# Storing the experts' second weight matrix as two chunks of 128 rows instead of two of 96

## The chip, the cores and the metric

The kernel runs on one core of a Trainium2 chip. The time is the device time of one execution in microseconds (us). Three runs of the kernel before gave 954.74, 946.64 and 956.92 us, with a median of 954.74. All rows shown come from one profiled execution of 954.72 us, whose span from first to last instruction is 952.8 us.

## The reference, cut to what matters

Four blocks follow each other on 1024 tokens of width 256, each a layer norm, a block and a residual sum: latent attention, a mixture of experts, rotary attention, and the same mixture of experts again. The mixture is

```
logits = x @ gate_w.T;  probs = softmax(logits);  weights, sel = top_k(probs, 4)       # 60 experts
for each expert e:                                                                     # I = 176
    gu = x @ w13[e].T                       # w13[e]: 352 x 256
    h  = silu(gu[:, :176]) * gu[:, 176:]
    out += cw[:, e, None] * (h @ w2[e].T)   # w2[e]: 256 x 176
out += sigmoid(x @ shared_gate_w.T) * shared_expert(x)
```

Everything is float32. The contraction of `h @ w2[e].T` is over 176, which is more than the 128 rows that one matmul can contract, so it is cut into two chunks.

## The kernel before, in words

The four blocks run one after the other; each expert block (`experts`, run twice, called phase 1 and phase 2 here) has a first part (layer norm, gate, routing lists, shared expert's first matmuls) and a second part, the expert steps.

Tokens are sorted by expert into slots of 32 rows. A **step** takes four slots (lanes), each with its own expert, so that four 32-column matmuls run beside each other on TensorE. There are 47 steps, handled in pairs (24 in each phase). Lane 0 reads its expert's weights where they landed; for the three other lanes the weights are first copied to a `lane` tile, two by VectorE (L1566 for w13, L1575 for w2) and one by ScalarE (L1491, L1499).

Weights come from HBM by the SP queue. For each expert there are two transfers: w13 (L948, 128 rows of 2,816 B, 352 KB) and w2 (L949, 96 rows of 2,048 B, 192 KB), both into entry `(r + 1) % 16` of a ring of 16 experts. The first 16 experts are issued in the first part (from 294 us in phase 1), without a wait. From then on SP does, for every further expert r (44 of them), `load_expert(r)`, which waits until the last step that used the entry has done its down matmuls, and then `confirm_expert(r - 4)`, which waits for the landing of both transfers of expert r - 4 and raises `w_ready` (L954). VectorE and ScalarE wait for `w_ready` before they copy a step's weights (`near_up`, `far_up`). Four experts are thus in flight.

POOL gathers each step's 128 token rows (L958, 1 KB each) and scatters its 128 result rows (L1355) by indirect transfers; these share the DMA engines with the weights.

TensorE, in each pair: transposes of the next pair's tokens (L1390, `xg` 128x128), transposes of the last pair's `h` (L1426), gate and up matmuls (L1408 and L1413, 352 columns) and down matmuls of two steps before (L1439 and L1444, 256 columns). `h` is `silu(gate) * up` with 176 columns filled (L1584) of `2 * IC`; the rest is set to zero once by POOL (L1350). The transposed `h`, `hTs` (L1515), and the w2 tiles have IC partitions: the two chunks take rows 0 to IC-1 and IC to 2*IC-1 of the contraction, with zero rows at the end.

After the last step of a phase the scattered rows are read back with eight transfers of 128 rows of 4 KB (`w<-y_rows`, L1339) and summed. The loads at the start of the kernel (attention weights, shared expert and others) are transfers of 128 rows too.

Of the kernel before, what the change touches and what calls it, by code (L numbers as in the profile page):

```python
# [32 lines left out]
NOPE, ROPE, VD, KVR = 128, 64, 128, 64  # L33
HD = D // HEADS
EXPERTS, TOP, INTER = 60, 4, 176
IC = 96
SHARED_CHUNKS = 6
SLOT = 32
LANES = P // SLOT
# [848 lines left out]
def experts(nc, g, a, tag, before, run, out):  # L888

    with ExitStack() as ctx:  # L890
        def sb(name, shape, dt=F32):
            return ctx.enter_context(nc.sbuf_tensor(name + tag, shape, dt))
# [18 lines left out]
        w13 = sb("w13", [P, RING, DC, 2 * INTER])  # L911
        w2 = sb("w2", [IC, RING, 2, D])
        x_gathered = g["x_gathered"]
# [355 lines left out]
        with ExitStack() as inner:  # L1269
# [9 lines left out]
            lane13 = sb("lane13", [P, LANE_DEPTH, COPIED, DC, 2 * INTER])  # L1279
            lane2 = sb("lane2", [IC, LANE_DEPTH, COPIED, 2, D])  # L1280
            act_g = sb("act_g", [P, 2, INTER])
            h = sb("h", [P, 2, 2 * IC])
            hT = sb("hTs", [IC, 2, 2, P])
            y = sb("y", [P, YD, D])
# [13 lines left out]
            def steps_of(p):  # L1298

                return range(2 * p, min(2 * p + 2, STEPS))  # L1300
# [23 lines left out]
            with nc.Block() as block:  # L1324
# [45 lines left out]
                def _(pe):  # L1370
# [48 lines left out]
                    def turn_h(p):  # L1419
# [3 lines left out]
                        for s, k in enumerate(steps_of(p)):  # L1423
                            for c in range(2):
                                col = (s * 2 + c) * P
                                last = pe.transpose(TH[0:IC, col:col + P], h[:, s, c * IC:(c + 1) * IC], g["ident"][:, :])  # L1426
                        last.then_inc(h_turned, 1)
# [53 lines left out]
                def _(act):  # L1481
# [28 lines left out]
                    def copy_h(p):  # L1510
                        act.wait_ge(h_turned, pairs_before + p + 1)
                        if p >= 1:
                            act.wait_ge(down_done, through(p - 1) - before_this)
                        n = len(steps_of(p))
                        act.activation(hT[:, 0:n, :, :], TH[0:IC, 0:n * 2 * P].rearrange("p (s c n) -> p s c n", s=n, c=2),  # L1515
                                       ACT.Copy).then_inc(hT_done, 1)
# [185 lines left out]
```

## Time and profile before

| | us |
|---|---|
| median of three runs | 954.74 |
| the profiled execution | 954.72 |
| its span | 952.8 |
| TensorE busy (matmuls) | 810.1 |
| VectorE busy | 558.8 |
| ScalarE busy | 419.7 |
| GpSimd busy | 395.8 |
| expert steps, phase 1 (first `h` transpose of the first pair to that of the last full pair) | 347.4 to 488.4 |
| the same, phase 2 | 775.3 to 915.3 |

Busy times are sums over the span, and matmul ends are modelled, so an engine's busy share over all 950 us says little about a stage. For a stage one reads the windows (busy time of each engine, granted clock, share of the DMA engines' time and the bytes moved in that stretch) and the waits in it.

### The profile page before, as it was taken

Reading aid. Unit: us, or ns where it says so; the run is one execution under the profiler, and the core shown is the slowest. Engines: PE = TensorE matmul, PEld = TensorE weight load, DVE = VectorE, ACT = ScalarE, POOL = GpSimd, SP = SyncE. Lnnn points to the kernel's source line nnn. Section 1 sums busy time; section 2 is a strip of 40 time slices with the busy share of each in tenths; the row PEclk is TensorE's granted clock in tenths of the full one; section 3 lists DMA queues with packets and bytes.
Section 4 is the critical chain, followed back from the end, with each engine's and each line's share of the span. In section 5 each row is a group of like instructions: output and inputs, shape, how many; then the busy total and the mean of one; then the engine's idle time right before and its main releaser. Section 6 shows DMA issues by size and latency. Waiting matters only on the chain. (4 is left out here: it accounts for less than half of the span.)

```text
span 952.8 us, 22100 instructions
## 1 busy us (share of the span) xinstructions
PE 810.1 (85%) x6384; PEld 501.6 (53%) x6384; DVE 558.8 (59%) x1388; ACT 419.7 (44%) x1086; POOL 395.8 (42%) x405
## 2 busy tenths in 40 slices
PE   4889999999698699977993699999698799978993
PEld 4556566666454354433453467777554454433452
DVE  3355455546378267756746476676568267665735
ACT  2354344444222147756650345455222147665740
POOL 1032232222212437765630456556312547765720
PEclk9999999999889989999897799999879999998997
DMA  8400000000105929999304000000105929999305
GB/s 319 182 2 0 1 0 0 0 1 1 45 0 155 247 79 294 303 293 294 102 8 177 0 2 0 0 0 2 35 10 149 255 89 302 294 298 291 95 2 221
DMA packets 49089, 108.31 MB, mean 114 GB/s; under 512 B 9740, under 2 KB 14794, under 8 KB 48480
## 3 DMA queue, kind: packets, MB, share of 16 engines
q1 hardware_dynamic: 39968, 90.31, 31.3%
q0 software_dynamic: 9024, 16.82, 6.3%
q8 instruction: 47, 0.77, 0.3%
q14 instruction: 50, 0.41, 0.1%
HBM read 99.47 MB, written 15.47 MB: 121 GB/s over the span
## 5 line engine op out<-in xcount | busy, mean ns | idle before, releaser
L690 POOL TENSOR_TENSOR prob<-prob,rinv 128x512 f32<-128x512 f32 (+1 forms) x128 | 105.3, 826 | 188.8 <-DVE rinv L834 188.3
L1355 POOL DMA_INDIRECT y_rows<-y,dest x94 | 103.1, 1097 | 102.5 <-ACT y L1523 83.7
L1408 PE MATMUL banks<-w,xgT 128*32 x376 | 134.6, 482 | 2.5 <-DVE lane L1566 2.0
L1413 PE MATMUL banks<-lane,xgT 128*32 128x352 f32 x1128 | 136.1, 483 | 0.0
L630 ACT ACTIVATE prob<-S,nmax 128x128 f32<-128x128 f32 (+1 forms) x256 | 104.9, 418 | 53.1 <-DVE nmax L828 52.4
L1566 DVE COPY lane<-w 128x704 f32 x188 | 93.5, 537 | 58.7 <-SPq L954 42.8
L459 PE MATMUL S<-kT,qT 128*128 (+2 forms) x512 | 119.9, 344 | 6.1 <-ACT qT L609 4.5
L958 POOL DMA_INDIRECT xg<-xn_rows,ids x94 | 107.4, 1143 | 41.4 <-issue 25.0
L1491 ACT ACTIVATE lane<-w 128x704 f32 x94 | 74.3, 791 | 65.2 <-SPq L954 38.6
L1444 PE MATMUL banks<-lane,hTs 96*32 96x256 f32 x1128 | 102.2, 391 | 0.0
L1439 PE MATMUL banks<-w,hTs 96*32 x376 | 100.3, 391 | 0.0
L843 DVE COPY probT<-T 128x512 f32<-128x512 f32 (+1 forms) x128 | 70.3, 551 | 46.9 <-PE T L479 46.5
L1079 PE MATMUL banks<-xnT,w_se_up 128*128 128x512 f32 x192 | 92.3, 635 | 0.0
L828 DVE TENSOR_REDUCE nmax<-S 128x2 f32<-128x512 f32 (+1 forms) x128 | 71.2, 556 | 32.0 <-PE S L460 30.9
L459 PEld LDWEIGHTS S<-kT,qT 128*128 128x128 f32 x512 | 77.3, 191 | 16.9 <-issue 4.1
L1056 POOL TENSOR_TENSOR shT<-sg,up 128x512 f32<-128x512 f32 x24 | 30.3, 1269 | 105.6 <-ACT up L1146 105.6
L1575 DVE COPY lane<-w 96x512 f32 x188 | 71.4, 419 | 0.0
L479 PE MATMUL T<-ident,prob 128*128 128x128 f32 x384 | 64.6, 278 | 5.9 <-POOL prob L690 3.2
L1439 PEld LDWEIGHTS banks<-w,hTs 96*32 96x32 f32 x376 | 42.3, 113 | 50.3 <-issue 34.6
L1408 PEld LDWEIGHTS banks<-w,xgT 128*32 128x32 f32 x376 | 35.2, 112 | 62.8 <-issue 62.6
L1079 PEld LDWEIGHTS banks<-xnT,w_se_up 128*128 128x128 f32 x192 | 38.4, 206 | 43.8 <-issue 43.4
L479 PEld LDWEIGHTS T<-ident,prob 128*128 128x128 f32 x384 | 43.7, 141 | 33.0 <-issue 22.8
(188 smaller groups left out, 1440.8 us busy)
## 6 DMA issues: line engine op xcount, KB each, us to landing
w<-w_dram SPq DMA_DIRECT2D x120, 352.0 KB
w<-w_dram SPq DMA_DIRECT2D x120, 192.0 KB
w<-y_rows SPq DMA_DIRECT2D x16, 512.0 KB, 7.5
w_wq_nopeT<-wq_nopeT_dram SPq DMA_DIRECT2D x1, 2048.0 KB, 8.3
w_wo_a<-wo_a_dram SPq DMA_DIRECT2D x1, 2048.0 KB, 15.0
xn_rows<-xn SPq DMA_DIRECT2D x2, 1024.0 KB, 4.4
w_se_up<-se_up_dram SPq DMA_DIRECT2D x1, 1536.0 KB, 19.1
xg<-xn_rows,ids POOLq DMA_INDIRECT x94
```

What stands on the lines that cost most here:

```text
L459: pe.matmul(to, qT[:, i, h, :], k_slice(b, i, h // 8), start=True, stop=True)
L479: last = pe.transpose(T[use.bank][:, at:at + P], prob[:, p % 4, j, kb * P:(kb + 1) * P], g["ident"][:, :])
L630: last = act.activation(prob[:, p % 4, j, 0:w], S[p % 4][:, j * 256:j * 256 + w], ACT.Exp, bias=nmax[:, i, h:h + 1], scale=1.0, accum_out= ...
L690: pool.tensor_tensor(prob[:, p % 4, :, 0:w], prob[:, p % 4, :, 0:w], rinv[:, i, 2 * p:2 * p + 2].unsqueeze(2).broadcast_to([P, 2, w]), ALU ...
L958: pool.indirect_dma_start(xg[:, k % STEP_DEPTH, :], None, g["xn_dram"], bass.IndirectOffsetOnAxis(ap=ids[:, k:k + 1].bitcast(U32), axis=0) ...
L1079: last = pe.matmul(bank[up_bank(n) + s][:, :], g["se_up"][:, c, col:col + P], g["xnT"][:, c, half * 512:(half + 1) * 512], start=(c == 0), ...
L1355: pool.indirect_dma_start(g["y_dram"], bass.IndirectOffsetOnAxis(ap=dest[:, k:k + 1].bitcast(U32), axis=0), y[:, k % YD, :], None, bounds_ ...
L1408: pe.matmul(G[p % 2][0:SLOT, s, 0:2 * INTER], xgT[:, p % 2, s, c, 0:SLOT], w13[:, bass.ds(at[k], 1), c, :].rearrange("p a n -> p (a n)"), ...
L1413: last = pe.matmul(G[p % 2][rows, s, 0:2 * INTER], xgT[:, p % 2, s, c, rows], lane13[:, k % LANE_DEPTH, lane - 1, c, :], start=(c == 0), s ...
L1439: pe.matmul(Y[s][0:SLOT, 0:D], hT[:, s, c, 0:SLOT], w2[:, bass.ds(at[k], 1), c, :].rearrange("p a n -> p (a n)"), start=(c == 0), stop=(c ...
L1444: last = pe.matmul(Y[s][rows, 0:D], hT[:, s, c, rows], lane2[:, k % LANE_DEPTH, lane - 1, c, :], start=(c == 0), stop=(c == 1), tile_posit ...
L1566: last = dve.tensor_copy(lane13[:, k % LANE_DEPTH, n, :, :], w13[:, bass.ds(e, 1), :, :].rearrange("p a c n -> p (a c) n"))
```

## The change

One constant is changed, the number of rows of a w2 chunk:

```diff
-IC = 96
+IC = 128
```

With it, w2 lies in DRAM as 60 x 128 x 2 x 256 instead of 60 x 96 x 2 x 256 (the host pads it with zeros). Each w2 transfer has 128 rows of 2,048 B, 256 KB. The tiles `w2`, `lane2` and `hTs` have 128 partitions, and `h` has 256 columns for each step, of which 176 are filled. The `h` transposes give 128 rows, and the down matmuls contract 128 rows in each chunk: 128 and 48 rows carry data, where before it were 96 and 80. No instruction is added, removed or moved on any engine; the instructions of L949, L1350, L1426, L1439, L1444, L1499, L1515 and L1575 have other shapes.

## Rows read from the trace of the kernel before

**Rows 1.** Windows: stretch, busy time of five engines, PEclk, DMA share, GB/s.

```profile
10.00:34.00 24.00, 19.36 (x125) 16.97 (x126) 8.57 (x27) 6.57 (x11) 4.29 (x4) 1.00 1.02 416
...
304.00:324.00 20.00, 20.00 (x83) 11.83 (x82) 8.39 (x15) 4.34 (x8) 6.21 (x6) 0.98 1.06 262
...
405.00:455.00 50.00, 39.68 (x460) 18.81 (x456) 29.04 (x66) 28.82 (x54) 30.11 (x28) 0.90 1.04 292
511.00:517.00 6.00, 0.00 (x0) 0.00 (x0) 5.93 (x16) 0.00 (x0) 0.00 (x0) 0.68 1.02 414
734.00:756.00 22.00, 22.00 (x87) 12.60 (x85) 8.53 (x16) 4.34 (x8) 7.79 (x7) 0.98 1.05 270
...
835.00:885.00 50.00, 41.73 (x490) 19.82 (x492) 29.04 (x67) 29.19 (x54) 30.45 (x28) 0.90 1.03 291
```

**Rows 2.** Waits in 405 to 460 us, then in 808 to 890 us.

```profile
DVE lane L1566 <- SPq L954: 19.4, 7, 4.0
...
DVE lane L1566 <- SPq L954: 22.4, 10, 3.9
```

**Rows 3.** Line L1426, two stretches of phase 1, then two of phase 2.

```profile
L1426 PE MATMUL banks<-ident,h x4: 272/273/312, 347.4 to 347.8; 128*96 128x128 f32 x4
...
L1426 PE MATMUL banks<-ident,h x6: 272/273/312, 488.4 to 497.4; 128*96 128x128 f32 x6
...
L1426 PE MATMUL banks<-ident,h x4: 272/272/315, 775.3 to 775.7; 128*96 128x128 f32 x4
...
L1426 PE MATMUL banks<-ident,h x4: 272/273/314, 915.3 to 915.7; 128*96 128x128 f32 x4
```

**Rows 4.** Steps of the last chain, phase 2: start us, us, what.

```profile
909.76 0.66 PE banks L1426 x4
...
915.30 0.64 PE banks L1426 x4
```

**Rows 5.** Timeline of PE, 400 to 430 us: start, us, instruction, idle before.

```profile
412.40 0.60 PE L1426 MATMUL banks<-ident,h 128*96 128x128 f32 x4
```

**Rows 6.** Page, parts 3 and 6: packets, MB, share; issues, count, KB each.

```profile
q0 software_dynamic: 9024, 16.82, 6.3%
...
w<-w_dram SPq DMA_DIRECT2D x120, 352.0 KB
w<-w_dram SPq DMA_DIRECT2D x120, 192.0 KB
```

**Rows 7.** Timeline of SP, phase 1: first and last refill of the ring.

```profile
350.53 0.34 SPq L948 DMA_DIRECT2D w<-w_dram  x1
...
453.24 0.33 SPq L948 DMA_DIRECT2D w<-w_dram  x1
```

**Rows 8.** Instruction groups by shape: count, busy us, mean ns, idle before.

```profile
L1408 PE MATMUL banks<-w,xgT 128*32 x376 | 134.6, 482 | 2.5 <-DVE lane L1566 2.0 <-issue 0.3
...
L1439 PE MATMUL banks<-w,hTs 96*32 x376 | 100.3, 391 | 0.0
L1566 DVE COPY lane<-w 128x704 f32 x188 | 93.5, 537 | 58.7 <-SPq L954 42.8 <-issue 14.9
...
L1575 DVE COPY lane<-w 96x512 f32 x188 | 71.4, 419 | 0.0
...
L1515 ACT ACTIVATE hTs<-banks 96x512 f32<-96x512 f32 x46 | 27.3, 593 | 30.7 <-PE banks L1426 29.8 <-issue 0.9
...
L1390 PEld LDWEIGHTS banks<-ident,xg 128*128 128x128 f32 x188 | 20.4, 144 | 43.8 <-issue 43.6
L1426 PEld LDWEIGHTS banks<-ident,h 128*96 128x96 f32 x188 | 19.6, 129 | 28.8 <-DVE h L1584 28.2
...
L1146 ACT ACTIVATE up<-banks 128x512 f32<-128x512 f32 x24 | 14.2, 592 | 0.0
```

**Rows 9.** Timeline of all engines at the start of phase 1's steps.

```profile
333.50 0.42 POOL L1350 MEMSET h<- 128x384 f32 x1 [2.22 <-POOLq L1038]
...
334.89 0.69 DVE L1555 COPY xgT<-banks 128x512 f32<-128x512 f32 x1 [14.71 <-PE banks L1390]
```

## The prediction

> **What bounds the kernel now.** I read the page first, then the windows, the waits, and one repeating instruction. The windows [rows 1] show the transfers: in the second half of the expert steps of either phase (405 to 455 us, 835 to 885 us) the DMA engines' share is 1.04 and 1.03, that is, all of their time, while TensorE is busy for 39.68 and 41.73 us of 50. The waits of the same stretches [rows 2] name what is late: VectorE waits 19.4 us and 22.4 us for SP's word (L954) that an expert's weights have landed, which is nearly all of its 42.8 us in the whole span (line L1566 of [rows 8]). The `h` transposes (L1426) come once in a pair of steps, so their distance is the time of a pair. Late in phase 2, when all weights are there, it is 915.30 - 909.76 = 5.54 us [rows 4]: that is what the steps cost when no transfer holds them. From the first to the last full pair there are 22 such distances: 488.4 - 347.4 = 141.0 us in phase 1, 915.3 - 775.3 = 140.0 us in phase 2 [rows 3], against 22 x 5.54 = 121.9. So late data costs 19.1 + 18.1 = 37.2 us. Up to 412.40 us [rows 5] 11 pairs took 65.0 us instead of 60.9: 4.1 us of phase 1's loss comes before any weights are late. If phase 2 has as much, 29 us are due to weights.
>
> The supply can be checked against this. A refill of the ring was issued at 350.53 us and the 44th at 453.24 [rows 7]: 102.71 / 43 = 2.39 us for each expert. An expert is 352 + 192 KB = 557 KB (thousand bytes), and the gathers and scatters moved 16.82 MB for 120 experts, 140 KB each [rows 6]. 697 KB at the window's 292 GB/s is 2.39 us, as issued. TensorE at its own pace takes 60 experts in 23.5 pairs, an expert in 2.17 us, and would need 697 / 2.17 = 321 GB/s. The expert steps are short of transfer rate by 9%.
>
> **The change part by part.** No instruction moves; the shapes do.
>
> *Bytes.* Each w2 transfer grows from 192 to 256 KB, by 65.5 thousand bytes. For the 44 refills of a phase that is 2.88 MB, and an expert with its gathers is 763 KB. The 16 experts loaded ahead add 1.05 MB, 4.0 us at 262 GB/s [rows 1]; I cost this at nothing, since the steps use these experts in turn and the last of the sixteen is wanted after most of 30 us of steps. With that cover gone it would be 4 us in each phase.
>
> *The rate.* This decides, and no row shows a w2 transfer of 128 rows, so I bound it. Lower end: the rate stays at 292 GB/s. Then an expert takes 2.61 us, 0.224 us more, 9.9 us in a phase, and since the steps wait for weights all of it reaches the end: +19.8 us. Upper end: the streams of this trace that have 128 rows in every transfer. The loads at the start (10 to 34 us) ran at 416 GB/s with a share of 1.02, and the reading of `y_rows` (511 to 517 us) at 414 GB/s with 1.02; per engine-busy time that is 25.5 GB/s for each of 16 engines. The weights alone, without gathers, w13 with 128 rows and w2 with 96 in turn, ran at 262 and 270 GB/s with shares of 1.06 and 1.05 (304 to 324 us, 734 to 756 us): 15.4 and 16.1 GB/s for each [rows 1]. So the engines are as busy in one stream as in the other, and each moves 40% less; they are held up, not idle. What sets this stream apart is the 96 rows of w2 and rows of 2 to 2.8 KB. I take the 96 rows as the cause. This is an assumption on how rows are dealt to the 16 engines, which no row shows: if evenly, an engine gets eight rows of a 128-row transfer and six of a 96-row one, so it no longer serves the same group of rows in w2 as in w13, and engines meet where they write. With 128 rows all transfers are cut alike. The rate wanted for full relief is 763 / 2.17 = 352 GB/s; the rate at which nothing changes is 763 / 2.39 = 319. The upper end, 414, is far above both, so even half of the way from 292 (353) suffices. I take full relief of the weights' part, 29 us; all 37.2 us is the upper end.
>
> The Trainium skill says on this, in "SBUF — State Buffer", section "Door 1: The DMA port swizzle", that partitions 0 to 63 are reached by eight of sixteen ports and 64 to 127 by the other eight. By that, 96 rows put eight rows on each port of the first half and four on each of the second, so that 32 more rows cost the slowest port nothing; the sum by this alone would be 954.7 us, no change. The trace does not show ports.
>
> *TensorE.* A matmul of 128 rows and 352 columns takes 482 ns on average, one of 96 rows and 256 columns 391 [rows 8]. The taller one costs less per column (1.37 against 1.53 ns), so rows do not appear in the time: nothing. The transposes of `h` load 128 columns instead of 96 as weights: 144 against 129 ns (L1390, L1426), 15 ns for 188 of them, at most 2.8 us if none lies beside other work; they follow each other in fours with the loads mostly beside the matmuls, so I take 0.5 us.
>
> *VectorE and ScalarE.* The copies keep 512 elements in a partition. `hTs` with 96 partitions took 593 ns, a ScalarE copy of 128x512 from PSUM 592 [rows 8]: nothing. For VectorE's w2 copy (419 ns at 96x512) the bound above is the 128x704 copy, 537 ns, which is wider too; nothing or, at worst, 118 ns for two copies a step, on an engine that idles over 40% of the stretch. The cover is VectorE's wait for weights; with it gone VectorE still has slack, at 29.04 us busy of 50.
>
> *The memset of `h`* (0.42 us for 384 columns) becomes 0.56 us, an estimate by columns. VectorE, which waits for it, starts at 334.89 us for another reason, 0.97 us after it ended [rows 9]: nothing.
>
> Sum: 954.7 - 29 + 0.5 = 926 us. The profiled execution (954.72) is at the median of the runs (954.74), so it can be carried over.
>
> **The rivals.** *Slower: the rate stays.* If the weights' rate comes from rows of 2 to 2.8 KB, or from two streams in turn, 128 rows change nothing and the bytes are paid in full: 954.7 + 19.8 = 974.5 us, 964 to 978 with a little better rate or with the 4 us of the loads ahead partly uncovered. For it: w13 already has 128 rows, and no row here shows w13 alone in a long stretch. Against it: the start loads, also from many arrays, kept 416 GB/s. It decides below 306 GB/s, where 763 / rate is 0.108 us over 2.39, times 88 refills. The Trainium skill has a rule that goes this way in "DMA: Bandwidth & Descriptors", section "Anatomy of one DMA": time is a fixed part plus bytes at 436 GB/s, whatever the number of rows; by it the change adds 0.15 us an expert, 13 us, 968 us, an estimate. The same rule has no room for 262 GB/s in a stream that is always full.
>
> *No change: the rate rises by what the bytes add.* An expert's two transfers take as long as now, and the waits stay: 306 to 335 GB/s, 945 to 964 us, likeliest 955. For it: if only w2's own transfers get better and w13's do not, the rate comes about here. Against it: nothing ties the gain to just the bytes added. The section on the ports of the Trainium skill, named above, gives this case.
>
> *Faster by less.* The rate gets to 335 to 352 GB/s, or the gathers of tokens become late in the weights' place: 10 to 20 us gained, 935 to 945 us.
>
> **How the numbers follow.** Forecast 0.48, with 917 (all of the 37.2 us) to 935 as its own range; faster by less 0.10; no change 0.16; slower 0.26. A measurement of this kernel can tell about 1%, 9.5 us. Faster by more than that 0.58, within it 0.16, slower 0.26. The range must take in cases of both signs: from 916, under which I leave 0.04, to 975, above which I leave about 0.08.
>
> **What would show it.** Right: GB/s above 350 in the weights' stream before the steps, at a DMA share near 1 or below; waits of `lane` for L954 near nothing; pairs of 5.5 to 5.8 us throughout; the first refills to the last in under 98 us. Wrong: 262 to 270 GB/s as before in that stretch, refills 2.6 us apart and more than 50 us of waits for L954. If the rate is above 350 and the time falls by under 10 us, the step on what the weights' lateness costs has failed; if the waits go but pairs are longer than 5.6 us, it was the price of rows on an engine.

## The result

| | before | after |
|---|---|---|
| median of the runs, us | 951.72 (946.64 to 956.92) | 915.26 (913.71 to 919.07) |
| the profiled execution, us (its span) | 954.72 (952.8) | 919.07 (917.2) |
| first to last full pair, phase 1, us | 141.0 | 125.5 |
| the same, phase 2, us | 140.0 | 126.1 |
| pace of the ring's refills, phase 1, us an expert | 2.39 | 2.00 |

The changed kernel takes 0.962 of the time (95% interval 0.955 to 0.969). Four runs of each stand in the first row, one more of before than was shown ahead. The gain was forecast, in its place and by its cause in broad terms, but the median lies 0.74 us under the range's lower end of 916 us. The profiled execution of the changed kernel is the slowest of its four, and lies inside the range.

### The profile page after: what moved, and what is told of

Same layout as the page of the kernel before. It is cut to its first block and busy times, and to the rows that moved or that the text cites. A ratio compares the mean times of both kernels' runs of the same rounds, so it can differ in the third digit from the quotient of the medians.

```text
span 917.2 us, 22100 instructions
## 1 busy us (share of the span) xinstructions
PE 791.1 (86%) x6384; PEld 495.0 (54%) x6384; DVE 561.6 (61%) x1388; ACT 420.3 (46%) x1086; POOL 398.6 (43%) x405
## 3 DMA queue, kind: packets, MB, share of 16 engines
q1 hardware_dynamic: 43808, 98.18, 29.1%
## 5 line engine op out<-in xcount | busy, mean ns | idle before, releaser
L1408 PE MATMUL banks<-w,xgT 128*32 x376 | 128.6, 465 | 2.6 <-DVE lane L1566 2.1
L1413 PE MATMUL banks<-lane,xgT 128*32 128x352 f32 x1128 | 130.1, 465 | 0.0
L1444 PE MATMUL banks<-lane,hTs 128*32 128x256 f32 x1128 | 97.4, 380 | 0.0
L1439 PE MATMUL banks<-w,hTs 128*32 x376 | 96.2, 379 | 0.0
L1079 PE MATMUL banks<-xnT,w_se_up 128*128 128x512 f32 x192 | 89.5, 620 | 0.0
L1575 DVE COPY lane<-w 128x512 f32 x188 | 71.7, 421 | 0.0
L1439 PEld LDWEIGHTS banks<-w,hTs 128*32 128x32 f32 x376 | 41.3, 110 | 45.8 <-issue 29.8
## 6 DMA issues: line engine op xcount, KB each, us to landing
w_wo_a<-wo_a_dram SPq DMA_DIRECT2D x1, 2048.0 KB, 16.2
```

The source lines that it names most:

```text
L1079: last = pe.matmul(bank[up_bank(n) + s][:, :], g["se_up"][:, c, col:col + P], g["xnT"][:, c, half * 512:(half + 1) * 512], start=(c == 0), ...
L1408: pe.matmul(G[p % 2][0:SLOT, s, 0:2 * INTER], xgT[:, p % 2, s, c, 0:SLOT], w13[:, bass.ds(at[k], 1), c, :].rearrange("p a n -> p (a n)"), ...
L1413: last = pe.matmul(G[p % 2][rows, s, 0:2 * INTER], xgT[:, p % 2, s, c, rows], lane13[:, k % LANE_DEPTH, lane - 1, c, :], start=(c == 0), s ...
L1439: pe.matmul(Y[s][0:SLOT, 0:D], hT[:, s, c, 0:SLOT], w2[:, bass.ds(at[k], 1), c, :].rearrange("p a n -> p (a n)"), start=(c == 0), stop=(c ...
L1444: last = pe.matmul(Y[s][rows, 0:D], hT[:, s, c, rows], lane2[:, k % LANE_DEPTH, lane - 1, c, :], start=(c == 0), stop=(c == 1), tile_posit ...
```

## The profile after

The windows of the changed kernel, with the columns of [rows 1]: the loads at the start, the stretch in which the ring's first experts are loaded ahead in phase 1 and in phase 2, and pieces of the steps of either phase.

```profile
10.00:34.00 24.00, 19.14 (x128) 16.52 (x128) 9.29 (x28) 7.17 (x13) 4.28 (x4) 1.00 1.02 415
...
300.00:322.00 22.00, 21.77 (x87) 12.34 (x85) 9.59 (x18) 4.54 (x9) 8.08 (x7) 1.00 1.01 361
...
712.00:734.00 22.00, 22.00 (x87) 12.63 (x85) 8.48 (x16) 4.34 (x8) 7.85 (x7) 0.98 0.96 353
...
380.00:430.00 50.00, 47.21 (x631) 23.76 (x633) 40.46 (x88) 37.88 (x69) 39.32 (x36) 1.00 1.04 391
...
800.00:840.00 40.00, 36.32 (x492) 18.51 (x484) 30.35 (x69) 29.76 (x54) 31.75 (x28) 1.00 1.04 391
```

The stream ahead of the steps moves 361 GB/s where it moved 262, at a lower share; in the steps it moves 391 where it moved 292. TensorE is busy for 47.21 of 50 us where it was for 39.68. The loads at the start, which the change doesn't touch, are as they were (416 and 415).

The share adds up the times of all packets and divides by 16 engines' time, so it can pass 1. Ahead of the steps it must be read beside the pace of the queue: in both kernels SP issues an expert there every 1.65 to 1.67 us, so the changed kernel's 622 thousand bytes an expert can't come faster than some 375 GB/s for long.

The page tells the same for the whole span (part 3: packets, MB, share of 16 engines): the queue of all direct transfers, before and in the changed kernel.

```profile
q1 hardware_dynamic: 39968, 90.31, 31.3%
...
q1 hardware_dynamic: 43808, 98.18, 29.1%
```

Before, 39,968 packets with 90.31 MB took 31.3% of the engines' 952.8 us, 298 us. Now 3,840 packets more (120 transfers by 32 rows, one packet for each row) take 29.1% of 917.2, 267 us. More bytes need less of the engines' time.

Two waits over the whole span (engine, what waited, releaser: us in total, times, longest us): SP for a landing and ScalarE for SP's word, each before and then in the changed kernel.

```profile
SPq L954 <- DMA w<-w_dram: 55.2, 67, 2.1
...
ACT lane L1491 <- SPq L954: 38.6, 22, 7.3
...
SPq L954 <- DMA w<-w_dram: 18.1, 17, 2.1
...
ACT lane L1491 <- SPq L954: 14.4, 8, 5.9
```

The groups by shape of the changed kernel, that answer to [rows 8]:

```profile
L1408 PE MATMUL banks<-w,xgT 128*32 x376 | 128.6, 465 | 2.6 <-DVE lane L1566 2.1 <-issue 0.5
...
L1439 PE MATMUL banks<-w,hTs 128*32 x376 | 96.2, 379 | 0.0
...
L1566 DVE COPY lane<-w 128x704 f32 x188 | 95.0, 545 | 20.0 <-issue 17.0 <-SPq L954 2.1
L1575 DVE COPY lane<-w 128x512 f32 x188 | 71.7, 421 | 0.0
...
L1515 ACT ACTIVATE hTs<-banks 128x512 f32<-128x512 f32 x46 | 27.5, 597 | 25.6 <-PE banks L1426 25.2 <-issue 0.4
...
L1426 PEld LDWEIGHTS banks<-ident,h 128*128 128x128 f32 x188 | 20.7, 141 | 9.7 <-DVE h L1584 9.2
```

VectorE's idle time for L954 went from 42.8 to 2.1 us: weights are hardly late for it any more. What a higher row count cost on an engine is seen in the means: 419 to 421 ns, 593 to 597, 129 to 141. The matmuls of w2 didn't get longer (391 to 379 ns).

The steps themselves, by line L1426 as in [rows 3]: first and last full pair of phase 1, then of phase 2.

```profile
L1426 PE MATMUL banks<-ident,h x4: 272/272/330, 340.4 to 340.8; 128*128 128x128 f32 x4
...
L1426 PE MATMUL banks<-ident,h x4: 272/273/332, 465.9 to 466.3; 128*128 128x128 f32 x4
...
L1426 PE MATMUL banks<-ident,h x4: 272/272/328, 753.2 to 753.5; 128*128 128x128 f32 x4
...
L1426 PE MATMUL banks<-ident,h x4: 272/273/329, 879.3 to 879.7; 128*128 128x128 f32 x4
```

With [rows 3] the 35.6 us between the two spans divide without a rest: up to the first pair 347.4 - 340.4 = 7.0, phase 1's pairs 141.0 - 125.5 = 15.5, from there to phase 2's first pair 286.9 and 287.3 = -0.4, phase 2's pairs 140.0 - 126.1 = 13.9, the end 37.5 and 37.9 = -0.4. So 29.4 us come from the steps, as forecast, and 7.0 us from a place for which the prediction had no term.

**The 7.0 us ahead of the steps.** Windows of the first part of phase 1 (layer norm to the first load of an expert, then on to the steps) and of pieces of it, first of the kernel before:

```profile
251.40:257.00 5.60, 1.59 (x8) 1.62 (x9) 3.81 (x17) 0.47 (x1) 2.98 (x2) 0.71 0.01 3
...
251.40:294.40 43.00, 36.92 (x123) 21.99 (x124) 29.07 (x89) 11.26 (x20) 9.33 (x7) 0.80 0.08 25
294.40:333.50 39.10, 29.02 (x110) 16.35 (x108) 17.64 (x35) 6.72 (x13) 15.10 (x13) 0.90 0.93 245
...
262.00:267.00 5.00, 5.00 (x24) 5.00 (x24) 0.00 (x0) 0.14 (x1) 0.00 (x0) 0.50 0.00 0
```

and of the changed one:

```profile
250.70:291.70 41.00, 33.23 (x123) 18.81 (x124) 28.19 (x89) 11.32 (x20) 10.96 (x7) 0.88 0.08 26
291.70:327.70 36.00, 27.27 (x110) 15.52 (x108) 17.58 (x35) 6.66 (x13) 15.14 (x14) 0.95 0.85 295
...
261.00:266.00 5.00, 5.00 (x25) 3.27 (x25) 1.81 (x4) 1.61 (x4) 0.00 (x0) 1.00 0.00 0
```

The same work takes 82.1 and 77.0 us; of the other 1.9 us, 0.7 lie ahead of these stretches and 1.2 between them and the first pair. PEclk is what to read: 0.80 and 0.90 before, 0.88 and 0.95 after. TensorE has little to do at the layer norm's start (1.59 of 5.6 us) and its clock falls to half (1.2 GHz); before, it is still there at 262 to 267 us, after, it is back at full (2.4 GHz) by 261. Taking the rest as full, half clock lasted, by estimate, 2 x (0.20 x 43.0 + 0.10 x 39.1) = 25 us before and 2 x (0.12 x 41.0 + 0.05 x 36.0) = 13 us after. The first of the two stretches of phase 1 ends before any w2 transfer has been issued, so w2's transfers cannot have shortened it there. The changed kernel has the long form too, in its own phase 2:

```profile
659.50:702.30 42.80, 36.70 (x122) 21.81 (x123) 28.86 (x88) 11.04 (x20) 9.34 (x7) 0.80 0.08 26
```

The short form turns up in runs 2, 4, 5, 6 and 10 below, in one phase or both, of which run 5 is much slower than before; its first stretch:

```profile
250.50:291.40 40.90, 33.12 (x123) 18.73 (x124) 28.07 (x89) 11.27 (x20) 10.96 (x7) 0.87 0.08 27
```

So it comes with slow transfers too, and may be an accident of the execution: the shortest execution of the kernel before in the sets of runs below took 944.11 us, 10.6 less than the one profiled. But it is not shown to be one. From the start of the layer norm to the first load of an expert, 39.8 to 40.9 us stand only in traces of kernels that load w2 as 128 rows: phase 1 of the changed kernel and of runs 5, 6 and 10, phase 2 of runs 2 and 6 (run 4's phase 2 has 42.3 with 1.6 us of a memset in them). In the two traces of the kernel before and in runs 3, 7, 11 and 12 all twelve such parts took 42.4 to 43.2 us, though run 12 too loads w2 as 128 rows. Part of the second stretch may also be the faster loads, since its share fell from 0.93 to 0.85. What shortens these parts stays open.

## The experiments

The theory at first was the prediction's: a transfer of 96 rows and one of 128 are dealt differently to the 16 engines, the engines hinder each other, and only when all are cut alike is the full rate to be had. Each run is compared with runs of the kernel before on the same chip.

**1. The kernel before, once more**, for how far one execution's parts can be trusted.

> The kernel before, unchanged. It gives the spread between executions of one kernel, above all of the time at which phase 1's steps begin (first h transpose at 347.4 us in the trace before, at 340.4 us in the changed kernel's trace). If those 7 us are chance (TensorE's granted clock in the first part), this run's start lies somewhere between 338 and 348 us, and the distance of the first to the last full pair is again 139 to 142 us in both phases. If the 7 us are the change's, the start is at 346 to 349 us again.

953.04 us. The full pairs took 138.8 and 141.6 us, together 280.4 against 281.0 in the first profile: the steps' time repeats within 1 us. The first pair began at 345.2 us instead of 347.4. So the places ahead of the steps vary by some us from one execution to the next, and the sum over the steps doesn't.

**2. Only the transfer has 128 rows.** All compute as before.

```diff
-w2 = sb("w2", [IC, RING, 2, D])
+w2 = sb("w2", [P, RING, 2, D])
...
-w2[:, bass.ds(at[k], 1), c, :].rearrange("p a n -> p (a n)"),
+w2[0:IC, bass.ds(at[k], 1), c, :].rearrange("p a n -> p (a n)"),
```

(against before: `IC` stays 96, the host pads w2 in DRAM to 128 rows, and the copies of w2 take rows 0 to 95 as the down matmuls do).

> Only the transfer is changed: w2 is stored and loaded with 128 rows (256 KB), of which the lower 96 are used in the old split, so that matmuls, copies and transposes keep their 96 rows. Theory A (how rows are dealt to the DMA engines): all of the gain is here, 911 to 920 us, 370 to 395 GB/s while the steps run, under 5 us of VectorE's waits for landed weights. Rival B (the compute side gains from 128 rows, or the zeros in the second chunk): 945 to 975 us, since the bytes are paid without the gain.

918.69 us (913.57 to 923.09), ratio 0.965 (0.959 to 0.971). Its windows ahead of the steps and in them:

```profile
304.00:324.00 20.00, 20.00 (x82) 11.90 (x81) 8.60 (x16) 4.20 (x8) 6.07 (x5) 0.97 1.01 373
360.00:410.00 50.00, 46.34 (x611) 23.23 (x600) 37.97 (x85) 37.18 (x68) 39.91 (x34) 1.00 1.04 387
```

373 and 387 GB/s, and full pairs of 127.1 + 124.9 = 252.0 us against 251.6 after. The gain in the steps is all in the shape of the transfer; how the contraction is cut, the taller tiles and the wider `h` are worth nothing that can be seen, in either direction.

**3. 112 rows.** `IC = 112`, otherwise the change as it is.

> Chunks of 112 rows, seven for each of 16 engines instead of eight or six. Theory A: seven does not match the eight rows of w13 either, so the stream stays slow: 260 to 300 GB/s in the weights' stream ahead of the steps; an expert is 730 KB with its gathers, at 292 GB/s 2.50 us, 0.11 us more than before for 88 refills, 950 to 965 us. Rival C (the rate grows smoothly with the number of rows or with the bytes in a row block of an engine): half way, 927 to 940 us.

965.96 us (961.96 to 971.88), ratio 1.014 (1.009 to 1.019), 1.4% slower than before. Its windows in phase 1, and ahead of the steps of phase 2:

```profile
304.00:324.00 20.00, 20.00 (x81) 11.66 (x80) 9.20 (x18) 3.59 (x7) 5.66 (x5) 0.95 1.05 272
...
405.00:455.00 50.00, 37.44 (x436) 17.73 (x432) 26.73 (x61) 26.95 (x50) 27.75 (x26) 0.91 1.04 290
...
742.00:764.00 22.00, 22.00 (x86) 12.36 (x84) 8.27 (x15) 4.34 (x8) 7.95 (x7) 0.98 1.05 312
```

Sixteen more rows bring nothing where it counts: 290 GB/s in the steps (284 in phase 2), the rate of 96 rows, with the bytes of 112. Ahead of the steps the rate was 272 GB/s in phase 1 and 312 in phase 2, where the kernel before had 262 and 270, and 277 and 281 in run 1. The full pairs take 146.2 + 149.5 = 295.7 us, 14.7 more than before. The prediction's slower rival, at half its bytes, is 9.9. So that rival is real, for a count that does not raise the rate.

**4. The bytes of before in 128 rows.** 192 KB as 128 rows of 1,536 B; what the down matmuls then read is not w2's rows in their places, so the result of the mixture is another.

```diff
-sp.dma_start(w2[:, j, :, :], a["w2"][bass.ds(e, 1)].rearrange("a p c n -> p (a c) n")).then_inc(w_loaded[j], 16)
+sp.dma_start(w2[:, j, :, :].rearrange("p c n -> p (c n)")[:, 0:384], a["w2"][bass.ds(e, 1)].rearrange("a p n -> p (a n)")).then_inc(w_loaded[j], 16)
...
+pool.memset(w2[:, :, 1, P:D], 0.0).then_inc(cleared, 1)
```

> w2's 192 KB as before, but cut as 128 rows of 1,536 B instead of 96 rows of 2,048 B. The matmuls then see other numbers than w2, and the last 128 columns of the tile are set to zero once in each phase by POOL; the work is the same in shape and count. In DRAM each sixteenth of the transfer still starts 12 KB after the one ahead of it, as with 96 rows. Theory A: full rate with the old bytes, 908 to 918 us, 350 GB/s or more. Rival D (the reading side in DRAM: pieces 12 KB apart are slow, 16 KB apart fast): slow as before, 940 to 957 us.

923.59 us (922.03 to 927.19), ratio 0.970 (0.966 to 0.974). The steps, by the line that is L1427 here, in phase 1:

```profile
L1427 PE MATMUL banks<-ident,h x4: 273/273/314, 349.3 to 349.7; 128*96 128x128 f32 x4
...
L1427 PE MATMUL banks<-ident,h x4: 272/273/312, 475.4 to 475.8; 128*96 128x128 f32 x4
```

126.1 us, and 125.6 in phase 2: 251.7, as with 256 KB. So once the rows are 128, a quarter fewer bytes in w2 bring nothing; the steps are at TensorE's pace, which wants 697 / 2.17 = 321 GB/s here, and from 365 to 415 us the transfers gave 360. Where w2's bytes lie in DRAM is no cause either, since an expert's 192 KB stand there as they did before. The total is above the 908 to 918 us that were expected, in part because the memset of what no transfer fills is not free (phase 1 of run 4):

```profile
253.64 1.80 POOL L1050 MEMSET w<- 128x2048 f32 x1 [9.67 <-POOLq L346]
...
256.75 1.63 POOL L168 TENSOR_TENSOR ln_rstd<-ln_var,halves 128x8 f32<-128x8 f32 x1
```

It stands on POOL ahead of the layer norm's own work, 1.8 us in each phase, 3.6 us.

**5. w13 spoilt instead of w2 mended.** The changed kernel, with w13 in two transfers of 96 and 32 rows. In runs 5 to 8 an expert has three transfers, so the count that marks it as landed goes from 32 to 48; the edits shown leave that out.

```diff
-sp.dma_start(w13[:, j, :, :], a["w13"][bass.ds(e, 1)].rearrange("a p c n -> p (a c) n")).then_inc(w_loaded[j], 16)
+for p0, p1 in ((0, 96), (96, P)):
+    sp.dma_start(w13[p0:p1, j, :, :], a["w13"][bass.ds(e, 1), p0:p1].rearrange("a p c n -> p (a c) n")).then_inc(w_loaded[j], 16)
```

> The changed kernel (w2 with 128 rows) with the same bytes, but w13's transfer cut into two, rows 0 to 95 and rows 96 to 127. Theory A (what counts is that all transfers deal their rows to the DMA engines alike): the slow stream is back, 260 to 300 GB/s ahead of the steps and 285 to 300 in them; 763 KB an expert at 292 GB/s, 2.61 us, 955 to 980 us. Rival E (the harm was in w2's own transfer or tile of 96 rows): 915 to 930 us, as in the run with w13 cut by columns, since both issue three transfers for an expert.

**6. Its control**: the same number of transfers and bytes, but w13 cut by columns, 128 rows of 1,408 B each.

```diff
-sp.dma_start(w13[:, j, :, :], a["w13"][bass.ds(e, 1)].rearrange("a p c n -> p (a c) n")).then_inc(w_loaded[j], 16)
+for c in range(DC):
+    sp.dma_start(w13[:, j, c, :], a["w13"][bass.ds(e, 1), :, c].rearrange("a p n -> p (a n)")).then_inc(w_loaded[j], 16)
```

> Control for three transfers an expert: the changed kernel with w13 cut into two transfers of 128 rows of 1,408 B. SP issues one transfer more for each expert, 0.52 us of its loop, so a refill takes 2.3 us instead of 1.8 to 2.1. All theories: 350 GB/s or more in bursts, DMA share below 1 in the steps, 915 to 932 us.

992.21 us (990.4 to 993.78), ratio 1.046 (1.041 to 1.051) for the first, 960.32 us (955.98 to 964.04), ratio 1.013 (1.006 to 1.019) for the second. In the steps, and SP's wait for a landing, first with 96 and 32 rows:

```profile
405.00:455.00 50.00, 36.20 (x420) 16.89 (x412) 22.77 (x53) 23.25 (x44) 23.78 (x23) 0.89 1.05 265
...
SPq L955 <- DMA w<-w_dram: 45.4, 46, 2.6
```

then cut by columns:

```profile
405.00:455.00 50.00, 37.13 (x444) 18.05 (x446) 28.25 (x63) 27.32 (x51) 27.29 (x26) 0.95 0.94 301
...
SPq L955 <- DMA w<-w_dram: 7.1, 3, 3.3
```

The control missed its expectation by 28 us, for a reason of its own: SP waited for a landing for only 7.1 us, and refilled an expert every 2.5 us all the same, against 2.00 in the changed kernel. A third transfer for each expert takes SP's own loop of loading and confirming past the 2.17 us that TensorE wants: the shortest distance of two refills is 2.30 us in run 6, and 1.78 us in the changed kernel. The same price is in run 5, which so came out above its expectation. Against the control, the cut into 96 and 32 rows costs 32 us more, has full engines (1.05) at less rate, and is waited for (45.4 against 7.1 us): here rows of another count in w13 spoil the stream, as they did in w2.

**7 and 8. Two that decide nothing.** The kernel before with w2 as 64 and 32 rows, and the changed kernel with w2 as 128 rows and 48 rows of 1,024 B (the other rows of the second chunk set to zero by POOL, for which the loads wait).

```diff
-sp.dma_start(w2[:, j, :, :], a["w2"][bass.ds(e, 1)].rearrange("a p c n -> p (a c) n")).then_inc(w_loaded[j], 16)
+for p0, p1 in ((0, 64), (64, IC)):
+    sp.dma_start(w2[p0:p1, j, :, :], a["w2"][bass.ds(e, 1), p0:p1].rearrange("a p c n -> p (a c) n")).then_inc(w_loaded[j], 16)
```

```diff
-sp.dma_start(w2[:, j, :, :], a["w2"][bass.ds(e, 1)].rearrange("a p c n -> p (a c) n")).then_inc(w_loaded[j], 16)
+for c, rows in ((0, P), (1, INTER - P)):
+    sp.dma_start(w2[0:rows, j, c, :], a["w2"][bass.ds(e, 1), 0:rows, c].rearrange("a p n -> p (a n)")).then_inc(w_loaded[j], 16)
```

> The kernel before with w2's 96 rows loaded as two transfers, 64 rows and 32 rows, four and two rows for each of 16 engines. Theory A: still not dealt as w13 is, so slow: 260 to 300 GB/s, 945 to 960 us. Rival P (it is a matter of row counts that are powers of two, 96 and 112 being none): 350 GB/s or more, 912 to 930 us.

> The changed layout without its zero rows: chunk 0 as a transfer of 128 rows of 1 KB, chunk 1 as one of 48 rows of 1 KB (three for each of 16 engines); the rest of chunk 1's tile is set to zero once in each phase by POOL, and SP waits for that. An expert is 541 KB instead of 623 KB. Theory A in its strict form (one transfer dealt otherwise slows the whole stream): 290 GB/s, 681 KB an expert with gathers, 2.33 us, 938 to 952 us. Rival F (only the bytes of the transfer that is dealt otherwise are slow, 49 KB of 541): 912 to 930 us.

984.15 us (ratio 1.038, 1.034 to 1.043) and 974.30 us (ratio 1.028, 1.023 to 1.032). Ahead of the steps, and SP's wait for landings, in the second of them:

```profile
304.00:324.00 20.00, 20.00 (x85) 12.41 (x85) 11.18 (x21) 3.25 (x6) 3.95 (x4) 0.91 0.81 241
...
SPq L955 <- DMA w<-w_dram: 5.1, 4, 1.5
```

A share of 0.81 and 5.1 us of waits: again the third transfer made SP the bound (no two refills are less than 2.29 us apart, in run 7 2.56), so neither the rate nor the time says anything on rows or bytes.

**9. Two transfers, w2 with 64 rows.** The kernel before, loading 64 of the 96 rows of each chunk (the others stay zero: 48 of the contraction's 176 rows are left out). No third transfer, 65.5 thousand bytes less for each expert than before, and a count that is a power of two, in case that is what matters. The loads wait for POOL's memset, which puts them some 6 us later in each phase.

```diff
-sp.dma_start(w2[:, j, :, :], a["w2"][bass.ds(e, 1)].rearrange("a p c n -> p (a c) n")).then_inc(w_loaded[j], 16)
+sp.dma_start(w2[0:64, j, :, :], a["w2"][bass.ds(e, 1)].rearrange("a p c n -> p (a c) n")).then_inc(w_loaded[j], 16)
...
+pool.memset(w2[:, :, :, :], 0.0).then_inc(cleared, 1)
```

> The kernel before with only the first 64 of w2's 96 rows loaded (128 KB, four rows for each of 16 engines), the other 32 rows left out of the computation: the tile is set to zero once in each phase by POOL, and SP waits for that. Two transfers an expert as before, so SP's pace ahead of the steps is 1.66 us an expert, 296 GB/s at most. What counts is the stream ahead of the steps (304 to 322 us). Rival P (row counts that are powers of two are fast): the engines need 15.4 * 1.02 / 25.5 of their time now, a DMA share of 0.65 to 0.80 at 285 to 296 GB/s. Theory A (not dealt as w13 is): the engines stay full, share 0.95 to 1.06 at 240 to 275 GB/s. The time of the whole is 915 to 960 us in either case, since a third of w2's bytes is gone.

944.99 us (939.2 to 951.93), ratio 0.995 (0.991 to 0.999). Ahead of the steps of phase 1 and phase 2:

```profile
310.00:322.00 12.00, 12.00 (x51) 7.29 (x50) 7.78 (x13) 2.17 (x4) 2.53 (x2) 0.94 0.97 258
...
738.00:752.00 14.00, 14.00 (x65) 8.73 (x64) 7.08 (x11) 3.14 (x6) 2.53 (x2) 1.00 0.98 271
```

The share stays at 0.97 and 0.98 where a power of two, if it helped, was to bring 0.65 to 0.80. But the rate need not be a limit of the engines here: ahead of the steps SP issued an expert every 1.81 us, so 492 thousand bytes cannot come faster than 272 GB/s. The steps say more. Their full pairs take 134.4 + 133.6 = 268.0 us, against 251.0 in run 10, and SP waits 21.0 us for landings against 15.0, with half the rows of w2. SP's own loop is longer too (1.94 us at the least, against 1.79), so the run speaks against the power of two and does not settle it. The rest of the 25 us by which it is slower than run 10 lies ahead of the steps, behind the memset.

**10. The changed kernel, once more.**

> The changed kernel once more. If the 6 to 7 us by which its profiled execution gained more than the steps' 29 us are chance (half-clock time in the first parts, 17.1 us in one of four instead of 27 to 31), this execution has 251 to 253 us from the first to the last full pair in both phases together, and its first parts may again be 43 + 38 us long from the layer norm to the first refill and from there to the steps. If they are the change's, at least one of the two first parts is 41 + 36 us again.

919.67 us (917.7 to 922.98), ratio 0.970 (0.966 to 0.975), full pairs of 125.3 + 125.7 = 251.0 us. The steps repeat within 0.6 us. The gain in this set is 31.3 us, that is, the steps' 29 to 30 and little else; the first comparison had 36.5, and run 2 had 32.1. The short first part is there again in phase 1, and not in phase 2.

**11 and 12. All with 96 rows, and the counts exchanged.** The runs so far show that a stream with another count than 128 is slow, not that unlike counts are why. Run 11 is the kernel before with w13 also at 96 rows, so that all weights are cut alike. Run 12 is the changed kernel with w13 at 96 rows and w2 at 128. Both leave out the last 32 rows of each chunk of w13, and both have two transfers for an expert.

```diff
-sp.dma_start(w13[:, j, :, :], a["w13"][bass.ds(e, 1)].rearrange("a p c n -> p (a c) n")).then_inc(w_loaded[j], 16)
+sp.dma_start(w13[0:96, j, :, :], a["w13"][bass.ds(e, 1)].rearrange("a p c n -> p (a c) n")).then_inc(w_loaded[j], 16)
...
-lane13 = sb("lane13", [P, LANE_DEPTH, COPIED, DC, 2 * INTER])
+lane13 = sb("lane13", [96, LANE_DEPTH, COPIED, DC, 2 * INTER])
...
-pe.matmul(G[p % 2][0:SLOT, s, 0:2 * INTER], xgT[:, p % 2, s, c, 0:SLOT],
+pe.matmul(G[p % 2][0:SLOT, s, 0:2 * INTER], xgT[0:96, p % 2, s, c, 0:SLOT],
```

> Both of an expert's transfers have 96 rows: the kernel before, with only the first 96 of 128 rows of each chunk of w13 loaded, copied and contracted (the other 32 are left out, so gate and up are over 192 of the 256 features). An expert is 270 + 197 = 467 thousand bytes, with its gathers 607; at 2.17 us an expert the steps want 280 GB/s. Theory A (engines hinder each other because rows of two counts are dealt differently): all weights are cut alike again, and the stretch of 304 to 318 us moves 20 to 23 GB/s for each busy engine, that is, above 320 GB/s where its share is 1, or a share clearly under 1. Rival B (a transfer of another count than 128 rows is slow by itself): 15 to 17 GB/s for each busy engine, 245 to 275 GB/s at a share of 1, as with 96 and 128 rows in turn. The time hardly tells them apart, since 280 GB/s is under what the mixed stream gave in the steps (292): 910 to 935 us by either, in the steps at a share of 0.75 to 0.9 by A and near 1 by B.

> The changed kernel with w13 at 96 rows (the other 32 rows of each chunk left out of load, copy and contraction) and w2 at 128: the counts are exchanged, in two transfers for each expert, so SP's work is as in the changed kernel. An expert is 270 + 262 = 532 thousand bytes, 84% of the changed kernel's 622. Theory A (rows of two counts are dealt differently) and rival B (a transfer of other than 128 rows is slow by itself) both want full engines at a low rate in the stretch of 304 to 320 us: 255 to 285 GB/s at a share of 1.0 or more, 16 to 17.5 for each busy engine, although the bytes are fewer. In the steps 672 thousand bytes at 292 GB/s are 2.30 us an expert against TensorE's 2.17: 0.13 x 88 = 11 us over the changed kernel, 922 to 938 us. Rival C (only w2's transfers suffer from 96 rows, since they are the shorter ones): above 340 GB/s there, no waits, 910 to 922 us.

Run 11: 929.77 us (928.73 to 932.84), ratio 0.977 (0.971 to 0.984). Run 12: 953.12 us (948.84 to 956.78), ratio 1.001 (0.998 to 1.005). Ahead of the steps and in them, run 11:

```profile
304.00:320.00 16.00, 16.00 (x75) 10.02 (x74) 7.45 (x14) 3.25 (x6) 3.80 (x3) 1.00 1.04 266
360.00:410.00 50.00, 46.51 (x609) 23.54 (x612) 38.71 (x85) 37.12 (x69) 38.60 (x35) 1.00 1.04 294
```

run 12:

```profile
304.00:320.00 16.00, 16.00 (x73) 10.12 (x72) 8.21 (x14) 3.26 (x6) 3.52 (x3) 0.96 1.05 256
...
405.00:455.00 50.00, 41.57 (x484) 20.19 (x480) 31.18 (x71) 30.14 (x55) 32.17 (x29) 0.90 1.04 273
```

Run 11 speaks against the theory as it stood: everything is cut alike, and a busy engine still moves 16.0 GB/s (266 / 16 / 1.04). Its time falls (full pairs of 129.5 + 130.3 us) because 607 thousand bytes an expert, at 294 GB/s, are 2.06 us, under TensorE's 2.17. Run 12 was expected at 922 to 938 by both theories and came at 953: it moves 14% fewer weight bytes than the changed kernel and takes 1.001 of before's time, where that takes 0.962 (0.970 in run 10). Its steps take 284.7 us. That is the plainest row of the study: bytes taken away, in the same number of transfers, lose the whole gain.

**All streams side by side.** Bytes of an expert's weights, the rate ahead of the steps at its share, what a busy engine moves (GB/s / 16 / share), and the time of an expert (bytes / rate):

| w13 rows, w2 rows | thousand bytes | GB/s (share) | per busy engine | us an expert |
|---|---|---|---|---|
| 128, 128 (after, two phases; run 2) | 622 | 361 (1.01), 353 (0.96); 373 (1.01) | 22.3, 23.0; 23.1 | 1.72, 1.76; 1.67 |
| 96, 96 (run 11) | 467 | 266 (1.04) | 16.0 | 1.76 |
| 128, 96 (before, two phases; run 1, two phases) | 557 | 262 (1.06), 270 (1.05); 277 (1.05), 281 (1.03) | 15.4, 16.1; 16.5, 17.1 | 2.13, 2.06; 2.01, 1.98 |
| 96, 128 (run 12) | 532 | 256 (1.05) | 15.2 | 2.08 |
| 128, 112 (run 3, two phases) | 590 | 272 (1.05), 312 (1.05) | 16.2, 18.6 | 2.17, 1.89 |
| 128, 64 (run 9, two phases) | 492 | 258 (0.97), 271 (0.98) | 16.6, 17.3 | 1.91, 1.82 |

The last column can't fall under the pace at which SP issues: about 1.65 us an expert, and 1.81 in run 9. The streams of 128 rows throughout, and run 9's, stand at that pace, so their engines might do it in less. The engines' time for all direct transfers of the whole span is a second measure, which does not rest on that stretch: share times span, 298 us for 90.31 MB before and 267 us for 98.18 MB after. Run 11 and then run 12:

```profile
q1 hardware_dynamic: 36128, 79.50, 28.6%
...
q1 hardware_dynamic: 39968, 87.36, 31.6%
```

That is 266 us and 302 us.

Both measures show two effects where I had one. First, 96 rows throughout take at least as long as 128 rows throughout (1.76 and 1.72 us; 266 and 267 us of engines' time), with three quarters of the bytes: a shorter transfer saves nothing. Second, unlike counts cost more than either. If each transfer kept the price that it has among its like, by bytes, w13 with 128 rows would be 1.72 x 360 / 622 = 1.00 us and w2 with 96 rows 1.76 x 197 / 467 = 0.74, together 1.74; the kernel before took 1.98 to 2.13, and run 12, with the counts exchanged and the same sum of 1.74, took 2.08. The unlike counts are thus worth 0.2 to 0.4 us an expert on top, an estimate from these rows. By the engines' time it is (298 - 267) / 120 = 0.26 and, in run 12, 0.29 us.

On the first effect bears the map of ports in the Trainium skill, "SBUF — State Buffer", section "Door 1: The DMA port swizzle": by it 96 rows put as many rows on each port of the first half as 128 do, from which one can work out, as an estimate, that 96 cost the time of 128. Run 11 agrees (1.76 against 1.72). By the same estimate the kernel before should have taken the 1.7 us of the changed one; it took 1.98 to 2.13.

What stays open: how the rows of a transfer fall to each engine, and where engines meet when counts differ. No row of these traces shows an engine alone.

## Why the prediction was right and wrong

- **The range, its lower end: wrong.** The step that failed is "full relief of the weights' part, 29 us; all 37.2 us is the upper end", carried over from one execution as a fixed base. It took the lateness within the steps as all that could be gained, had no term for the parts ahead of the steps, and so put the lower end at 954.72 - 37.2 = 917 (916 in the range). The steps gave 29.4 us and stayed well within that end. What broke it lies outside the steps. With the fourth run the median of before is 951.72 us, 3.0 under the base, and it is 948.3 to 953.14 in the sets of runs above. And the medians lie 36.5 us apart, 7.1 more than the steps gave; in the two profiled executions 7.0 us of that kind stand ahead of phase 1. Part of it, perhaps all, is the luck of the executions compared: the kernel before was 2.2 us earlier there in run 1, and runs 2 and 10 gained 32.1 and 31.3 us, 1 to 4 more than their steps, with medians inside the range. What made the 7 us is not shown; the rows give the place (the first part of phase 1, by its granted clock), not the cause. The runs of before that were shown, 946.64 to 956.92, had part of this spread in them: 8 us under the base. A lower end of 954.72 - 37.2 - 8 would have been 909 to 910.
- **The size of the steps' gain: right.** 29 forecast, 29.4 measured. The lateness that was not put down to weights, 8.2 us (4.1 in each phase), stands at 125.5 + 126.1 - 2 x 121.9 = 7.8 us after. Splitting the lateness at the first late weight [rows 5] was what made the term exact; that phase 2 has as much as phase 1 was assumed, and holds.
- **The supply: right.** 763 thousand bytes each 2.17 us needed 352 GB/s; the stream could give more, 387 to 391 GB/s, and the refills went from 2.39 to 2.00 us. The first refill to the last took 85.9 us; "under 98" was said.
- **The reason for the rate: right in its direction, half right in what it says.** "With 128 rows all transfers are cut alike" would have given run 11 the changed kernel's rate for each busy engine, and it did not (16.0 against 22.3 GB/s). By the estimates above, being alike is worth 0.2 to 0.4 us an expert, most of what the change gave; that the count is 128 let the added bytes pass at no cost. For this change the two can't differ, so the number came out: that much is luck.
- **The slower rival (rate of 292 kept, 974.5 us): fell**, with the mechanism that it needs shown in run 3, where 112 rows keep 290 GB/s and the bytes are paid. The Trainium skill's rule in "DMA: Bandwidth & Descriptors", section "Anatomy of one DMA", by which time beyond a fixed part goes by bytes, is a fit that the section gives for transfers issued by GpSimd, and gave 968 us as an estimate; carried over to SP's transfers, the kernel before and run 12 contradict it, with fewer bytes than the changed kernel being slower. **No change**, 955 us by the ports alone, fell too, though run 11 agrees with what the ports alone give where all counts are 96.
- **The small terms: right.** Weight loads of `h` 129 to 141 ns (15 were allowed for); VectorE's copy +2 ns, ScalarE's +4 ns; memset of `h` 0.42 to 0.53 us. Run 2, without any of these, has the same steps within 0.4 us, so together they are nothing. The 0.5 us was not to be seen.

## What to carry to other kernels

Read the rate together with the share of the engines' time and the pace of the queue that issues: where the queue could issue faster than the data come, a stream at full share with two thirds of another's rate is hindered, and its bytes are the wrong thing to save. In a busy stream try 128 rows for every transfer, with padding if need be, and change the row count before the number of transfers, since a further transfer for each item can make the issuing queue the bound. When a range is made from one execution's rows, add the spread of the whole runs to its ends and ask which parts the sum has no term for, even where the term itself is known well.

## What the runs showed of the hardware that I had not expected

- Transfers of 96 rows took as long as ones of 128 with a third more bytes (1.76 and 1.72 us an expert, 266 and 267 us of engines' time in the span), and the two kinds in turn took longer than either (1.98 to 2.13; 298 and 302 us).
- 112 rows were little or no better than 96 ahead of the steps (272 and 312 GB/s, against 262 to 281) and no better in them (290 and 284, against 292 and 291); with 64 rows each busy engine moved 16.6 to 17.3 GB/s, at SP's pace.
- A third transfer for an expert lengthened SP's refill loop from 2.00 us to between 2.4 and 2.8 us, with SP hardly waiting for data (4.9 to 7.1 us in runs 6 to 8).
- The first part of the expert block took 82.1 or 77.0 us, by how long TensorE's clock stayed at half; within one execution of the changed kernel its first stretch took 41.0 us in one phase and 42.8 in the other.
